# GpSimd makes the next normalised value ahead of the low part, the third quarter's blocks move into the last steps, and TensorE goes bank by bank from step 4

## The diff under test

GpSimd's loop makes the value of step p+1 (sum and product) ahead of the low part of step p-2. Its differences and low parts of the second quarter (low_first) are split into two that stand one step apart. The third quarter's blocks are made earlier, as soon as the steps that read the W tiles below them are done: b21_hi, t2 and t4 in steps 13 to 15, between the parts of weff. GpSimd makes only t2_raw, t4_raw and b21_lo there and nothing behind the steps; VectorE makes t3_raw and b22_lo, and subtracts the low parts of t2, t3 and t4 for both quarters at once (2048 elements a partition). VectorE's low half of b (low_b) and of P (low_p) come ahead of the low parts of t3 and t4. TensorE takes every step from 4 on bank by bank (accumulate), which waits for both parts of weff, where before only each quarter's last step was taken so. The load of the next x waits for s3 as well, which is made later. Buffers in W's place change their order, t4 ahead of b22 and t3; that part of the diff is left out.

```diff
...
@@ -193,6 +193,7 @@
         first_lo_made = sem("first_lo_made")
         t_whole_g = sem("t_whole_g")
         t_whole_v = sem("t_whole_v")
+        t3_first_made = sem("t3_first_made")
         b21_hi_made = sem("b21_hi_made")
         b22_hi_made = sem("b22_hi_made")
         t2_hi_made = sem("t2_hi_made")
@@ -428,6 +429,7 @@
             def next_x(b):
                 sp.wait_ge(xk_lo[0], b + 1)
                 sp.wait_ge(xk_lo[1], b + 1)
+                sp.wait_ge(s3_made, b + 1)
                 sp.wait_ge(s4_made, b + 1)
                 load_x(b + 1)
 
@@ -528,11 +530,14 @@
                 g.tensor_tensor(t1_raw[:, rows, :], b12_raw[:, rows, :], b11_raw[:, rows, :],
                                 ALU.subtract).then_inc(t1_made, 1)
 
-            def low_first(q):
+            def low_b11(q):
                 rows = slice(q * QI, (q + 1) * QI)
                 pool.wait_ge(b11_hi_made, q + 1)
                 g.tensor_tensor(b11_lo[:, rows, :], b11_raw[:, rows, :], b11_hi[:, rows, :].bitcast(f32),
                                 ALU.subtract).then_inc(first_lo_made, 1)
+
+            def low_t1(q):
+                rows = slice(q * QI, (q + 1) * QI)
                 pool.wait_ge(t1_hi_made, q + 1)
                 g.tensor_tensor(t1_lo[:, rows, :], t1_raw[:, rows, :], t1_hi[:, rows, :].bitcast(f32),
                                 ALU.subtract).then_inc(first_lo_made, 1)
@@ -540,11 +545,6 @@
             def whole_t(t, a, b):
 
                 g.tensor_tensor(t[:, ROWS2, :], a[:, ROWS2, :], b[:, ROWS2, :], ALU.subtract).then_inc(t_whole_g, 1)
-
-            def low_block(lo, whole, hi, hi_made_, lo_made_):
-                pool.wait_ge(hi_made_, 1)
-                g.tensor_tensor(lo[:, ROWS2, :], whole[:, ROWS2, :], hi[:, ROWS2, :].bitcast(f32),
-                                ALU.subtract).then_inc(lo_made_, 1)
 
 
             norm_wait(pool, 0)
@@ -584,31 +584,31 @@
             low_weff(3)
             normalise(6)
             add_eye(5)
-            for p in range(6, STEPS + 1):
-                if p - 2 < LAST:
-                    low_weff(p - 2)
+            for p in range(6, STEPS):
                 if p + 1 < STEPS:
                     weigh(p + 1)
                     normalise(p + 1)
+                low_weff(p - 2)
 
                 if p in (7, 11):
                     sum_t1(p // NJ - 1)
-                if p in (9, 13):
-                    low_first(p // NJ - 2)
-            low_weff(LAST)
-
-            weff_used_wait(pool, LAST - 1)
+                if p in (8, 12):
+                    low_b11(p // NJ - 2)
+                if p in (10, 13):
+                    low_t1(p // 13)
+
+            weff_used_wait(pool, LAST - 3)
             pool.wait_ge(m_raw, 4 * (NQ - 1))
             whole_t(t2_raw, b22_raw, t1_raw)
+            low_weff(LAST - 1)
+            weff_used_wait(pool, LAST - 2)
             pool.wait_ge(t_whole_g, 1)
             whole_t(t4_raw, b21_raw, t2_raw)
-            low_block(b21_lo, b21_raw, b21_hi, b21_hi_made, b21_lo_made)
-            whole_t(t3_raw, b22_raw, b12_raw)
-            low_block(b22_lo, b22_raw, b22_hi, b22_hi_made, b22_lo_made)
-            pool.wait_ge(t_whole_g, 3)
-            low_block(t2_lo, t2_raw, t2_hi, t2_hi_made, t2_lo_made)
-            low_block(t3_lo, t3_raw, t3_hi, t3_hi_made, t3_lo_made)
-            low_block(t4_lo, t4_raw, t4_hi, t4_hi_made, t4_lo_made)
+            pool.wait_ge(t_whole_g, 2)
+            pool.wait_ge(b21_hi_made, 1)
+            g.tensor_tensor(b21_lo[:, ROWS2, :], b21_raw[:, ROWS2, :], b21_hi[:, ROWS2, :].bitcast(f32),
+                            ALU.subtract).then_inc(b21_lo_made, 1)
+            low_weff(LAST)
 
         @block.scalar
         def _(act):
@@ -726,19 +726,18 @@
             masks(6, range(4, NM))
             for bank in range(1, 4):
                 take_m(0, bank)
-            for m in range(7, STEPS + 2):
+            for m in range(7, STEPS):
 
                 ended = m // NJ - 1 if m >= 6 and m % NJ == 2 and m < 16 else None
                 older = m // NJ - 1 if m >= 7 and m % NJ == 3 and m < 17 else None
                 oldest = m // NJ - 2 if m >= 8 and m % NJ == 0 and m < 18 else None
                 if m + 2 < STEPS:
                     copy_delta(m + 2)
-                if m < STEPS:
-                    masks(m, range(0, 3))
-                    if ended is not None:
-                        take_ut(ended)
-                        take_m(ended, 0)
-                    masks(m, range(3, NM))
+                masks(m, range(0, 3))
+                if ended is not None:
+                    take_ut(ended)
+                    take_m(ended, 0)
+                masks(m, range(3, NM))
                 if ended is not None:
                     take_m(ended, 1)
                 high_weff(m - 2)
@@ -805,31 +804,36 @@
 
             for kh in range(2):
                 high_x(0, kh)
-            high_s12(0)
-            high_s3(0)
-            high_s4(0)
-            high_u(0)
-            weff_used_wait(act, LAST - 1)
+
+            weff_used_wait(act, LAST - 3)
             high_block(b21_hi, b21_raw, ROWS2, b21_hi_made)
-            take_ut(NQ - 1)
-            high_bank(0)
-            high_block(b22_hi, b22_raw, ROWS2, b22_hi_made)
-            for bank in range(1, 4):
-                high_bank(bank)
-            high_u(1)
             act.wait_ge(t_whole_g, 1)
             high_block(t2_hi, t2_raw, ROWS2, t2_hi_made)
+            high_weff(LAST - 1)
+            weff_used_wait(act, LAST - 2)
+            act.wait_ge(t_whole_g, 2)
+            high_block(t4_hi, t4_raw, ROWS2, t4_hi_made)
+            high_weff(LAST)
+            high_s12(0)
+            weff_used_wait(act, LAST - 1)
+            high_block(b22_hi, b22_raw, ROWS2, b22_hi_made)
+            high_s4(0)
+            act.wait_ge(t3_first_made, 1)
+            high_block(t3_hi, t3_raw, ROWS2, t3_hi_made)
+            high_u(0)
+            take_ut(NQ - 1)
+            for bank in range(4):
+                high_bank(bank)
+            high_s3(0)
+            high_u(1)
+            act.wait_ge(t_whole_v, 2)
+            high_block(t2_hi, t2_raw, ROWS3, t2_hi_made)
             act.wait_ge(u_hi_ready, 2)
             act.wait_ge(u_lo_ready, 2)
             stack_u(0)
             copy_p1(0)
-            act.wait_ge(t_whole_v, 2)
-            high_block(t2_hi, t2_raw, ROWS3, t2_hi_made)
-            act.wait_ge(t_whole_g, 3)
-            high_block(t3_hi, t3_raw, ROWS2, t3_hi_made)
             act.wait_ge(t_whole_v, 4)
             high_block(t3_hi, t3_raw, ROWS3, t3_hi_made)
-            high_block(t4_hi, t4_raw, ROWS2, t4_hi_made)
             act.wait_ge(t_whole_v, 6)
             high_block(t4_hi, t4_raw, ROWS3, t4_hi_made)
             high_b(0)
@@ -1037,8 +1041,7 @@
 
             def low_block(lo, whole, hi, hi_made_, lo_made_):
                 dve.wait_ge(hi_made_, 2)
-                v.tensor_tensor(lo[:, ROWS3, :], whole[:, ROWS3, :], hi[:, ROWS3, :].bitcast(f32),
-                                ALU.subtract).then_inc(lo_made_, 1)
+                v.tensor_tensor(lo[:], whole[:], hi[:].bitcast(f32), ALU.subtract).then_inc(lo_made_, 1)
 
             def low_u(half):
                 dve.wait_ge(u_hi_ready, half + 1)
@@ -1160,28 +1163,38 @@
             weff_lo_wait(dve, LAST - 1)
             weff_wait(dve, LAST)
             sum_s12(0)
-            sum_s3(0)
+            low_x(0, 0)
             sum_s4(0)
-            low_x(0, 0)
             low_s12(0)
+
+            weff_used_wait(dve, LAST - 1)
+            dve.wait_ge(m_raw, 4 * (NQ - 1))
+            v.tensor_tensor(t3_raw[:, ROWS2, :], b22_raw[:, ROWS2, :], b12_raw[:, ROWS2, :],
+                            ALU.subtract).then_inc(t3_first_made, 1)
             low_x(0, 1)
-            low_s3(0)
+            dve.wait_ge(t3_first_made, 1)
+            dve.wait_ge(t_whole_g, 1)
+            dve.wait_ge(b22_hi_made, 1)
+            v.tensor_tensor(b22_lo[:, ROWS2, :], b22_raw[:, ROWS2, :], b22_hi[:, ROWS2, :].bitcast(f32),
+                            ALU.subtract).then_inc(b22_lo_made, 1)
             low_s4(0)
             low_u(0)
+            sum_s3(0)
             for bank in range(4):
                 low_bank(bank)
-            weff_used_wait(dve, LAST - 1)
             whole_t(t2_raw, 1, t1_raw)
             low_u(1)
             whole_t(t3_raw, 1, b12_raw)
             dve.wait_ge(t_whole_v, QI)
             whole_t(t4_raw, 0, t2_raw)
+            low_s3(0)
             dve.wait_ge(t_whole_v, 3 * QI)
+            dve.wait_ge(t_whole_g, 2)
             low_block(t2_lo, t2_raw, t2_hi, t2_hi_made, t2_lo_made)
+            low_b(0)
+            low_p(0)
             low_block(t3_lo, t3_raw, t3_hi, t3_hi_made, t3_lo_made)
-            low_b(0)
             low_block(t4_lo, t4_raw, t4_hi, t4_hi_made, t4_lo_made)
-            low_p(0)
             make_y11(0)
             low_x(1, 0)
             make_u2(0)
@@ -1374,11 +1387,7 @@
```

(18 more changed lines are left out.)

## What the kernel has to compute

```python
# first layer
lora_delta = lora_B @ lora_A * (32.0 / 64)
cb = codebook / max(abs(codebook))
scale = exp(scale_log)                                   # one for each row and group of 128
normalized = (weight + lora_delta).reshape(O, I // 128, 128) / scale
thresholds = (cb[:-1] + cb[1:]) * 0.5
quantized = cb[searchsorted(thresholds, normalized, side='left')]
w_eff = ((quantized - normalized + normalized) * scale).reshape(O, I) + lora_delta
x = x + x @ w_eff.T
# second layer
out = x + x @ W + (x @ A[adapter]) @ B[adapter]
```

## Baseline

| what | value |
|---|---|
| time, median of 3 runs | 344.46 us (343.78 to 344.52) |
| the profiled execution's own time | 343.39 us |
| its span in the profile | 341.7 us |
| TensorE busy, share of the span | 304.3 us, 89% |
| VectorE | 259.6 us, 76% |
| ScalarE | 170.1 us, 50% |
| GpSimd | 120.8 us, 35% |

### One profiled run, no edit

One profiled execution on the slowest core, in us unless ns is written; L12 is line 12 of the kernel. 1 busy time (PEld: TensorE's weight loads), 2 busy tenths in 40 slices (PEclk: granted clock), 3 DMA queues, 4 the chain that ended last, 5 costly groups with the idle time before them and its releaser, 6 DMA issues.

```text
span 341.7 us, 4533 instructions
## 1 busy us (share of the span) xinstructions
PE 304.3 (89%) x1402; PEld 248.4 (73%) x1402; DVE 259.6 (76%) x429; ACT 170.1 (50%) x273; POOL 120.8 (35%) x106
## 2 busy tenths in 40 slices
PE   1487797998898688999499999999999999999996
PEld 1465685787677566888377788888888888888884
DVE  6999999988888879959969594873957839558441
ACT  3898987775867566568314322442323413332200
POOL 0799998374947584299500000000000000000000
PEclk9999899899999999999989999999999999999999
DMA  6972100100000300041013708044071260621102
GB/s 196 342 272 85 34 32 0 35 31 31 33 31 33 153 2 0 0 108 78 15 46 80 230 28 271 8 163 144 0 267 40 85 222 0 220 87 61 61 33 92
DMA packets 13329, 31.16 MB, mean 91 GB/s; under 512 B 2306, under 2 KB 7682, under 8 KB 12290
## 3 DMA queue, kind: packets, MB, share of 16 engines
q1 hardware_dynamic: 13314, 30.98, 26.9%
HBM read 22.58 MB, written 8.39 MB: 91 GB/s over the span
## 4 chain that ended last, share of the span: by engine, by line
PE 53%; POOL 20%; ACT 10%; DVE 8%; issue 5%; DMA 2%; ACTq 0%; SPq 0%; POOLq 0%; DVEq 0%
PE acc L1404 10%; PE acc L1403 10%; PE acc L1405 10%; ACT mask L636 7%; POOL w_lo L488 5%; POOL norm L512 4%; POOL weff_lo L521 4%; PE ps_u L1390 3%; POOL norm L505 3%; PE q_ps L1403 3%; PE q_ps L1404 3%; PE q_ps L1405 3%; DVE t_lo L1040 2%; PE acc L1310 2%; PE acc L1409 2%
## 5 line engine op out<-in xcount | busy, mean ns | idle before, releaser
L963 DVE SCALAR_TENSOR_TENSOR q_ps<-mask,dcb,q_ps 128x512 f32<-128x512 uint8 x96 | 71.8, 748 | 1.7 <-ACT mask L636 0.5
L636 ACT ACTIVATE mask<-norm,negbrk 128x512 uint8<-128x512 f32 x96 | 61.5, 712 | 21.5 <-POOL norm L512 20.6
L1310 PE MATMUL acc<-w_hi,weff_hi 128*128 128x512 f32 x104 | 29.5, 420 | 8.3 <-ACT weff_hi L645 6.1
L521 POOL TENSOR_TENSOR weff_lo<-quan,weff_hi 128x256 fp32r<-128x256 f32 x32 | 24.0, 775 | 30.3 <-ACT weff_hi L645 30.3
L1310 PEld LDWEIGHTS acc<-w_hi,weff_hi 128*128 128x128 f32 x104 | 18.9, 193 | 15.5 <-ACT weff_hi L645 8.1
L1319 PE MATMUL acc<-w_lo,weff_hi 128*128 128x512 f32 x104 | 28.3, 418 | 0.0
L1328 PE MATMUL acc<-w_hi,weff_lo 128*128 128x512 f32 x104 | 26.7, 399 | 1.4 <-POOL weff_lo L521 1.4
L770 ACT ACTIVATE s_hi<-s_whole 128x1024 fp32r<-128x1024 f32 x8 | 8.5, 1060 | 37.0 <-DVE s_whole L1065 37.0
L774 ACT ACTIVATE s_hi<-s_whole 128x512 fp32r<-128x512 f32 x8 | 5.0, 630 | 42.1 <-DVE s_whole L1072 42.1
L1404 PE MATMUL acc<-t_lo,s_hi 128*128 128x512 f32 x64 | 25.7, 401 | 0.0
L1403 PE MATMUL acc<-t_hi,s_hi 128*128 128x512 f32 x64 | 25.5, 399 | 0.0
(11 more groups left out here) (171 smaller groups left out, 828.1 us busy)
## 6 DMA issues: line engine op xcount, KB each, us to landing
x_raw<-xT SPq DMA_DIRECT2D x8, 1024.0 KB, 5.8
y_out<-y SPq DMA_DIRECT2D x14, 512.0 KB, 2.8
stage<-w SPq DMA_DIRECT2D x8, 512.0 KB, 6.3
b_raw<-lora_b SPq DMA_DIRECT2D x64, 64.0 KB, 2.2
wraw<-weight SPq DMA_DIRECT2D x14, 256.0 KB, 2.8
y_out<-y SPq DMA_DIRECT2D x4, 256.0 KB, 2.0
stage<-weight SPq DMA_DIRECT2D x2, 256.0 KB, 7.1
stage<-lora_a SPq DMA_DIRECT2D x8, 64.0 KB, 3.0
```

The costliest lines, as they stand in the source:

```text
L521: g.tensor_tensor(weff_lo[:, k % 3, t, :], quan[:, k % 3, row_tile(t)], weff_hi[:, k % 3, t, :].bitcast(f32), ALU.subtract).then_inc(weff_ ...
L636: a.activation(mask[:, k % 2, i, :], norm[:, k % NN, :], ACT.Sign, bias=negbrk[:, i + 1:i + 2]).then_inc(mask_ready, 1)
L963: v.scalar_tensor_tensor(out=bank, in0=mask[:, k % 2, n - 1, :], scalar=dcb[:, n:n + 1], in1=bank, op0=ALU.mult, op1=ALU.add).then_inc(sel ...
L1310: t_.matmul(acc[2 * i + h][:], weff_hi[:, k % 3, t, i * P:(i + 1) * P], w_hi[:, j * OP + t, h * HB:(h + 1) * HB], start=first and t == 0, ...
```

## A guess before measuring

A loop through GpSimd, ScalarE and VectorE was taken to bound steps 7 to 15, and a wait for P's low half the tail. Sum: 344.5 - 5 (steps) - 5 (tail) = 334.5 us, range 330.5 to 340.

## Measured

The kernel now needs 4.0% less time.

The kernel after takes 330.72 us (median of 4 runs, 329.46 to 332.73), the kernel before 344.49 us beside it: 13.8 us less, a ratio of 0.960 (95% interval 0.954 to 0.967). The profiled execution took 329.66 us, with a span of 327.5 us against 341.7.

What follows compares the result with a forecast made beforehand.

Steps and rivals of the forecast that it cites:

- two terms of 5 us each: Steps 7 to 15 and the tail behind the last step: about 5 us each, 344.5 to 334.5 us.
- The main cause: Steps 7 to 15: GpSimd's low part stands ahead of the next normalised value; VectorE waits 9.7 us in all.
- The step that failed: Steps 7 to 15: TensorE could give back about 7 us to 130 us, 1 more to 150; stage gives about 5.
- The price of the bank order and of the early blocks: In the steps: TensorE needs the low part at its start, blocks come between weff's parts; 1 to 2 us on both.
- The rival: Steps 13 to 15's blocks delay weff; bank order bares low-part latency, about 1 us in twelve steps: 346 us; slower 0.08.
- Behind the steps: Tail: TensorE's 4.7 us wait for P's low half goes, and the 0.83 clock, about 1 us more; about 5 us.
- two causes: Behind the last step: P's low half waits behind two low blocks, drawn out while GpSimd works; TensorE stands 4.7 us.
- The 2.7 us that the forecast took for a block: Behind the last step: VectorE's low blocks of 1024 elements take 2.7 us in the mean, drawn out while GpSimd works.

## Review

### Why the prediction held, and why its gain was too small

The prediction said 334.5 us, 10 us less than before, from two terms of 5 us each; the kernel takes 330.7 us, 13.8 us less.

**The main cause, as forecast: GpSimd's order in the loop.** Before, GpSimd took the low part of an old step first, had to wait for ScalarE's high part of it, and only then made the next step's value, for which ScalarE's masks and VectorE's first count stood still: VectorE waited 9.7 us, eight times. With that order alone changed in the old kernel the time fell from 344.4 to 333.1 us; with that order alone put back in the new kernel it rose from 330.7 to 343.8 us and VectorE's wait was 9.6 us again. The same edit gives 11.3 us one way and 13.1 us the other. That TensorE was not the limit before shows in a trace of the old loop in which its granted clock was 0.83 from 110 to 130 us: the steps ended at 152.4 us all the same.

**The step that failed: the size of this term.** It was put at about 7 us, of which 5 were to be left. With the value's order alone it measured 10.7 us in the trace. The forecast took TensorE's idle time from 90 to 150 us (about 8 us) as the most that could be regained. What was regained are TensorE's seven waits for weff in the steps, 9.0 us from 83 to 133 us, of which 0.9 us lie ahead of 90 us. Both lines of the old kernel are gone with the value made first:

```profile
PE acc L1310 <- ACT weff_hi L645: 5.3, 5, 1.4
...
PE ps_u L1264 <- POOL weff_lo L521: 3.7, 2, 2.9
```

The step times tell more than the idle time. From the start of step 8 to that of step 14 the old kernel took 48.0 us (8.0 a step), with the value's order alone 39.3 us (6.6 a step). Steps 8, 9 and 12 became 1.3 to 1.5 us shorter, about what the two low parts took in the chain (1.44 us, one right behind the other; the forecast read a gap of 0.45 us between them, in which GpSimd was still at the first). But steps 10 and 11 together became 4.5 us shorter: a quarter's last step needs the low part at its start, and TensorE had waited 2.9 us for that of step 11.

The idle time also leaves out that a wait costs more than its length. The chain of the old kernel shows eight matmuls behind a wait of 1.2 us and eight without one before them (start us, us, what):

```profile
132.59 2.13 PE acc L1310 x8
...
139.18 1.86 PE acc L1310 x8
```

The second row counts from the end of the matmul before it; that group's first matmul started 0.16 us earlier, at 139.01 us, in overlap with it. A wait takes this overlap away, and it is 0.16 of the 0.27 us between the rows. Behind waits of 0.9 and of 1.4 us eight of them took 2.41 us. The 1.7 us between the idle time regained (9.0) and the gain (10.7) is about what seven such restarts of 0.27 us add up to (1.9 us). That is an estimate, no run isolates it, and a slow group is not always a wait's: one of 2.11 us stands at 115.5 us of the kernel with the value's order alone, with no wait before it.

**The price of the bank order and of the early blocks** was put at 1 to 2 us. The steps end at 144.6 us, against 141.7 with the value's order alone: 2.9 us, and that is less than the whole price. The trace with the value's order alone has a stretch at a lower clock, the new kernel with its steps by parts (all high by high, then high by low, then low by high, as in the old one) has none there:

```profile
60.00:65.00 5.00, 5.00 (x13) 3.58 (x14) 5.00 (x10) 5.00 (x10) 1.09 (x2) 0.66 0.17 54
...
60.00:65.00 5.00, 5.00 (x20) 3.63 (x21) 5.00 (x10) 5.00 (x10) 1.04 (x1) 1.00 0.17 57
```

Step 5 starts 1.5 us later in the first (68.6 against 67.1 us), and since TensorE hardly stands still from there on, that delay stays to the end of the steps. So the price is better read stretch by stretch:

| kernel | start of step 14, us | steps end, us | between, us |
|---|---|---|---|
| the old one | 139.0 | 152.4 | 13.4 |
| the old one, value's order alone | 128.2 | 141.7 | 13.4 |
| the new one, steps by parts | 126.7 | 142.0 | 15.3 |
| the new one | 128.5 | 144.6 | 16.1 |

The early blocks cost 1.9 us in the last two steps. The bank order costs 1.8 us up to step 14 and 0.8 us behind it. These are estimates from one trace each; 1.1 us of the bank order's 2.6 come back behind the steps. In the last steps GpSimd's block stands ahead of step 15's low parts, and TensorE waits for these (new kernel):

```profile
131.62 3.27 POOL L609 TENSOR_TENSOR b_lo<-b_raw,b_hi 128x1024 fp32r<-128x1024 f32 x1
134.85 2.84 POOL L523 TENSOR_TENSOR weff_lo<-quan,weff_hi 128x256 fp32r<-128x256 f32 x2
...
137.84 0.35 PE L1277 MATMUL ps_u<-weff_hi,a_hi 128*128 128x256 f32 x1 [2.45 <-POOL weff_lo L523]
```

With the steps by parts that wait is 1.5 us. Up to step 14 TensorE stands 0.7 us each at the start of steps 8 and 12, the first ones of a quarter; the trace names no engine for these two, and the cause is open. Its two waits of 1.5 us for a low part, before steps 4 and 5, cost nothing in the end: the last matmuls of step 6 start at 79.5 us with them and at 79.4 us without.

**The rival, that these two items turn the change into a loss,** named a real hazard and gave it too high a price: about 1 us in each of twelve steps. In the new kernel TensorE stands at the start of four that it takes in the new order, steps 4, 5, 8 and 12. The hazard comes true as soon as the value's order is taken away: the steps then end at 158.6 us, 6.2 us later than before the change, with GpSimd's blocks ahead of step 15's low part, and the gain behind the steps just makes up for it (343.8 us). With the value made early there is more room for the blocks, and the total stays a gain.

**Behind the steps** 5 us were forecast and 6.4 us measured: 4.7 us of wait for the low half of P, 1.3 us for the slow matmuls behind it (forecast at about 1 us), and 0.4 us of smaller things. From 171 to 174 us of the old kernel the granted clock is 0.57, mostly the level of 1.2 GHz:

```profile
171.00:174.00 3.00, 3.00 (x9) 2.37 (x8) 1.82 (x2) 0.00 (x0) 0.00 (x0) 0.57 0.40 119
```

3 us at 0.57 hold 1.7 us of work at full clock, so this cost 1.3 us, an estimate. The wait had two causes, as the prediction had it, and each remedy alone takes most of it. P's half moved forward in the old kernel, where GpSimd still works, left a wait of 2.9 us in one trace (3.3 us off the span); with the value's order added to that it left 0.4 us. P's half moved back in the new kernel, where GpSimd is empty, brought back a wait of 1.7 us, not 4.7. In the new kernel, with both, no wait is left.

**The collision of VectorE and GpSimd** shows in single forms. While GpSimd works on t_lo, VectorE's t_lo, with both inputs in SBUF, takes 3.39 us in the mean in place of 1.2; its t_raw, with one input in PSUM, takes 0.68 us beside a GpSimd that never stops. Both lines are of the old kernel, from 138 to 165 us:

```profile
L1040 DVE TENSOR_TENSOR t_lo<-t_raw,t_hi 128x1024 fp32r<-128x1024 f32 x2 | 6.7, 3389 | 0.4 <-ACT t_hi L671 0.4
...
L1035 DVE TENSOR_TENSOR t_raw<-acc,t_raw 128x512 f32<-128x512 f32 x4 | 2.6, 681 | 0.0
```

The 2.7 us that the forecast took for a block was the mean of these two and of a third of 1.23 us, which ran when GpSimd was done. The half of b took 3.27 us beside GpSimd here and 1.22 us in the new kernel.

This also says why GpSimd may run through the steps at little cost: VectorE's sums there have an operand in PSUM and keep 0.74 to 0.75 us in every kernel. The Trainium skill states this in "SBUF — State Buffer", section "Who interferes with whom": a VectorE instruction with two SBUF inputs contends with a GpSimd instruction that reads SBUF, and one with at most one SBUF input, outside the two-port modes, does not. These rows agree.

**Nothing but the two orders is needed.** The old kernel with only the value ahead and P's half ahead took 329.6 us; the whole change took 330.7 us, and the two can't be told apart. Moving blocks into the steps buys 1.7 us behind them (182.9 against 184.6 us in the traces) and, with the bank order, pays 3.5 us in them (144.6 against 141.1 us). The new kernel with TensorE's steps by parts took 328.3 us, not clearly apart from either.

### What to carry to other kernels

Where an engine works in order and feeds a loop, let it make what others wait for before it waits for something itself: one swap of two items gave 11 us of 344 here. Size the gain by the times of whole steps and not by the idle time of one stretch, look for the steps that wait for more than the others (here the last of a quarter), and then test each part alone, since a bundle may hold one that costs (here TensorE's bank order, 2.6 us in the steps of one trace). Keep VectorE's operations with two SBUF inputs away from a stretch in which GpSimd runs one instruction behind another.

### What the runs showed of the hardware

- One VectorE block of 1024 elements, 1.2 us when alone, lasted 8.13 us beside three GpSimd blocks that ran back to back for 7.18 us: it ended 1.1 us behind the third. In the trace of the old kernel the two engines took turns instead, and two of VectorE's blocks took 3.39 us each in the mean beside GpSimd's of about 3.1 us; with both orders changed the first took 2.90 us. Which of the two comes about is not fixed by the program: the old kernel's code up to the end of that block is the same as in the run with 8.13 us.
- The granted clock after one and the same wait of TensorE can differ: behind 2.5 us of waiting it was 1.00 in one trace and 0.66 (from 138 to 142 us) in another with the same instructions up to there, and the steps ended 1.8 us apart. Behind a wait of 4.9 us it was 0.50 for 3 us. A slow stretch costs its time only where TensorE has no slack: one of 0.83 from 110 to 130 us left the end of the old loop's steps where it was, at 152.4 us. The Trainium skill has idle TensorE fall to its lower level in "TensorE: Matmul & The Clock Gate", section "What's actually happening"; these rows agree that it happens behind a wait, and the two traces show that it did not behind each.
